# A node term moved from the softmax into the message stream, as two more columns of each head

## The diff under test

Each head of xl and xr gets two more columns, so that a row of both grows from 512 to 528. For xl they hold lin and -lin, for xr zero. The weights of the two columns are 1 and -1, so that max(lin, 0) - max(-lin, 0) = lin joins the score in the reduce. A chunk now has 264 columns and takes a PSUM bank of its own, three banks in turn: four gathers and four passes of VectorE for each group in place of two of each, and the gathers run three chunks ahead in place of two groups. The prepare phase writes the wider rows and no lin_tab, and adds lin to the score of the self loops. The softmax loads no lin_b, takes a plain maximum of the scores, and ScalarE reads the scores themselves; a score buffer is free again once the exponential has read it.

```diff
+HX = HEADS * (HD + 2)
...
-                eng.tensor_copy(xlr[:, k, :], plr[:, :]).then_inc(xlr_ready, 1)
-                eng.wait_ge(xlr_ready, i + 1)
+                heads = xlr[:, k, :].rearrange("p (a w) -> p a w", w=HD + 2)
+                both = plr[:, :].rearrange("p (a d) -> p a d", d=HD)
+                if i < 2:
+                    step(eng.memset(heads[:, HEADS:2 * HEADS, HD:HD + 2], 0.0))
+                step(eng.tensor_copy(heads[:, :, 0:HD], both))
+                step(eng.tensor_tensor(prod_l[:, :].rearrange("p (h d) -> p h d", d=HD), heads[:, 0:HEADS, 0:HD],
+                                       att_lin[:, :].rearrange("p (h d) -> p h d", d=HD), ALU.mult))
+                step(eng.tensor_reduce(lin[:, :], prod_l[:, :].rearrange("p (h d) -> p h d", h=HEADS), AX.X, ALU.add))
+                eng.tensor_copy(heads[:, 0:HEADS, HD], lin[:, :])
+                eng.tensor_scalar(heads[:, 0:HEADS, HD + 1], lin[:, :], -1.0, None, ALU.mult).then_inc(xlr_ready, 1)
                 if i >= 1:
                     eng.wait_ge(self_ready, i)
-                    eng.wait_ge(lin_ready, i)
-                eng.tensor_tensor(msg[:, :], xlr[:, k, 0:HID], xlr[:, k, HID:2 * HID], ALU.add).then_inc(self_msg, 1)
-                step(eng.tensor_tensor(prod_l[:, :], xlr[:, k, 0:HID], att_lin[:, :], ALU.mult))
+                eng.tensor_tensor(msg[:, :].rearrange("p (h d) -> p h d", d=HD), heads[:, 0:HEADS, 0:HD],
+                                  heads[:, HEADS:2 * HEADS, 0:HD], ALU.add).then_inc(self_msg, 1)
                 eng.wait_ge(self_msg, i + 1)
                 eng.scalar_tensor_tensor(out=prod[:, :], in0=msg[:, :], scalar=0.0, in1=att_b[:, :],
                                          op0=ALU.max, op1=ALU.mult).then_inc(self_act, 1)
-                eng.tensor_reduce(lin[:, i, :], prod_l[:, :].rearrange("p (h d) -> p h d", h=HEADS), AX.X, ALU.add)\
-                   .then_inc(lin_ready, 1)
                 eng.wait_ge(self_act, i + 1)
-                eng.tensor_reduce(e_self[:, i, :], prod[:, :].rearrange("p (h d) -> p h d", h=HEADS), AX.X, ALU.add)\
-                   .then_inc(self_ready, 1)
+                step(eng.tensor_reduce(e_self[:, i, :], prod[:, :].rearrange("p (h d) -> p h d", h=HEADS), AX.X, ALU.add))
+                eng.tensor_tensor(e_self[:, i, :], e_self[:, i, :], lin[:, :], ALU.add).then_inc(self_ready, 1)
...
-            def gather(g, u):
+            def gather(g, u, found, some):
+
+                here = found[CH]
+                for c in some:
+                    bank = (CH * u + c) % 3
+                    eng.wait_ge(ready, 1)
+                    eng.wait_ge(turned_hots, g + 4)
+                    eng.wait_ge(weighed, CH * g + c + 1)
+                    for t, tile in enumerate((found[c], here)):
+                        for q, part in enumerate((xlr_hi, xlr_lo)):
+                            mm = eng.matmul(msgs[:, bank * 512:bank * 512 + HX], hot_t[:, u % 2, 2 * c + t, :],
+                                            part[:, bass.ds(tile, 1), t * HX:(t + 1) * HX].rearrange("p a n -> p (a n)"),
+                                            start=(t == 0 and q == 0), stop=(t == 1 and q == 1))
+                    mm.then_inc(gathered, 1)
+
+            def accumulate(g, u, found):
...
-                accumulate(g, u)
-                if not isinstance(g, int) or g + 2 < NG:
-                    gather(g + 2, (u + 2) % U)
+                found = numbers(g)
+                gather(g, u, found, (3,))
+                accumulate(g, u, found)
+                if not isinstance(g, int) or g + 1 < NG:
+                    gather(g + 1, (u + 1) % U, numbers(g + 1), (0, 1, 2))
...
+            heads = att_b[:, :].rearrange("p (h w) -> p h w", h=HEADS)
+            step(eng.tensor_scalar(heads[:, :, 0:HD], att_in[:, :].rearrange("p (h d) -> p h d", h=HEADS), 0.8, None, ALU.mult))
+            step(eng.memset(heads[:, :, HD], 1.0))
+            step(eng.memset(heads[:, :, HD + 1], -1.0))
...
-                eng.wait_ge(gathered, 2 * g + 2)
+                eng.wait_ge(gathered, CH * g + CH)
...
+            def weigh(g, u, some):
+                for c in some:
+                    bank = (CH * u + c) % 3
+                    eng.wait_ge(ready, 1)
+                    eng.wait_ge(gathered, CH * g + c + 2 * CH + 1)
+                    if c == 0:
+                        eng.wait_ge(score_ready, g + 2)
+                    eng.scalar_tensor_tensor(out=prod[:, c * HX:(c + 1) * HX], in0=msgs[:, bank * 512:bank * 512 + HX],
+                                             scalar=0.0, in1=att_b[:, :], op0=ALU.max, op1=ALU.mult).then_inc(weighed, 1)
+
             def body(g, u, three):
-                for h in range(2):
-                    bank = (2 * u + h) % 3
-                    eng.wait_ge(ready, 1)
-                    eng.wait_ge(gathered, 2 * g + h + 5)
-                    if h == 0:
-                        eng.wait_ge(score_ready, g + 2)
-                    eng.scalar_tensor_tensor(
-                        out=prod[:, h * 512:(h + 1) * 512].rearrange("p (c d) -> p c d", c=2),
-                        in0=msgs[:, bank * 512:(bank + 1) * 512].rearrange("p (c d) -> p c d", c=2), scalar=0.0,
-                        in1=att_b[:, :].unsqueeze(1).broadcast_to([P, 2, HID]), op0=ALU.max, op1=ALU.mult)\
-                       .then_inc(weighed, 1)
-                if not isinstance(g, int) or g + 2 < NG:
-                    turn_hots(g + 2, (u + 2) % U, three[(u + 2) // 3])
+                weigh(g, u, (0, 1))
+                if not isinstance(g, int) or g + 1 < NG:
+                    turn_hots(g + 1, (u + 1) % U, three[(u + 1) // 3])
+                weigh(g, u, (2, 3))
                 eng.wait_ge(ready, 1)
-                eng.wait_ge(weighed, 2 * g + 5)
+                eng.wait_ge(weighed, CH * g + CH + 3)
                 eng.tensor_reduce(score[:, bass.ds(g * CH * HEADS, CH * HEADS)],
-                                  prod[:, :].rearrange("p (a d) -> p a d", d=HD), AX.X, ALU.add).then_inc(score_ready, 1)
+                                  prod[:, :].rearrange("p (a w) -> p a w", w=HD + 2), AX.X, ALU.add).then_inc(score_ready, 1)
...
-                    eng.wait_ge(topped, half((q - 2) * HEADS + HEADS - 1, d) + 1)
+                    eng.wait_ge(prob_ready, half((q - 2) * HEADS + HEADS - 1, d) + 1)
                 eng.dma_start(scores[:, t % 4, :], s_tab[t * P * NPAD:(t + 1) * P * NPAD, :]
                               .rearrange("(p s) h -> p (s h)", p=P)).then_inc(scores_in[t % 4], 16)
-                if t == 0:
-                    eng.dma_start(lin_b[:, :, :], lin_tab.rearrange("h n -> (h n)").partition_broadcast(P)).then_inc(lin_in, 16)
                 if t == 1:
-                    eng.dma_start(landed, xlr_tab.rearrange("(t p) n -> p t n", p=P)[:, :, 0:HID]).then_inc(xl_in, 16)
+                    eng.dma_start(landed, xlr_tab.rearrange("(t p) n -> p t n", p=P)[:, :, 0:HX]).then_inc(xl_in, 16)
...
+                    if n >= HEADS:
+                        eng.wait_ge(turned, half(n - HEADS, d) + 1)
+                    eng.activation(prob[:, d, h, :], scores[:, t % 4, :].rearrange("p (s h) -> p h s", h=HEADS)[:, h, :], ACT.Exp,
+                                   bias=low[:, t, h:h + 1])\
                        .then_inc(prob_ready, 1)
 
...
-                    eng.wait_ge(lin_in, 16)
                     eng.wait_ge(scores_in[t % 4], 16 * (t // 4 + 1))
-                    if n >= HEADS:
-                        eng.wait_ge(turned, half(n - HEADS, d) + 1)
-                    eng.tensor_tensor_reduce(prob[:, d, h, :], scores[:, t % 4, :].rearrange("p (s h) -> p h s", h=HEADS)[:, h, :],
-                                             lin_b[:, h, :], 1.0, -BIG, ALU.add, ALU.max, top[:, t, h:h + 1]).then_inc(topped, 1)
+                    eng.tensor_reduce(top[:, t, h:h + 1], scores[:, t % 4, :].rearrange("p (s h) -> p h s", h=HEADS)[:, h, :],
+                                      AX.X, ALU.max).then_inc(topped, 1)
```

More of the change, by code:

```diff
@@ L43, in prepare_phase @@
 def prepare_phase(nc, sem, x, src, dst, edge_weight, rms_w, w_down, wl, wr, att,
-                  edge_tab, base_tab, xlr_tab, lin_tab, s_tab, chunk_tab, routed, cell_row):
+                  edge_tab, base_tab, xlr_tab, s_tab, chunk_tab, routed, cell_row):
     PIECES = 4
@@ L123, in prepare_phase @@
         xdT = sb("xdT", [P, HID], F32)
-        xlr = sb("xlr", [P, 2, 2 * HID], F32)
+        xlr = sb("xlr", [P, 2, 2 * HX], F32)
         att_b = sb("att_b", [P, HID], F32)
@@ L127, in prepare_phase @@
         att_lin = sb("att_lin", [P, HID], F32)
-        lin = sb("lin", [P, NT, HEADS], F32)
+        lin = sb("lin", [P, HEADS], F32)
         tp = ps("tp", [P, D])
@@ L196, in prepare_phase @@
         self_ready = sem("pr_self_ready")
-        lin_ready = sem("pr_lin_ready")
         tabs_out = [sem(f"pr_tabs_out{k}") for k in range(2)]
@@ L243, in _ @@
```

(83 more changed lines are left out.)

## The program it belongs to

```python
xl = (x @ Wl).reshape(n, H, D)
xr = (x @ Wr).reshape(n, H, D)
msg = xl[src] + xr[dst]
act = jnp.where(msg > 0, msg, NEG_SLOPE * msg)   # NEG_SLOPE = 0.2
e = jnp.einsum('ehd,hd->eh', act, att)
m = jax.ops.segment_max(e, dst, num_segments=n)
p = jnp.exp(e - m[dst])
denom = jax.ops.segment_sum(p, dst, num_segments=n)
alpha = p / (denom[dst] + 1e-16)
out = jax.ops.segment_sum(alpha[..., None] * xl[src], dst, num_segments=n)
```

## The kernel as it stood

| | |
|---|---|
| time, median of 3 runs | 2962.99 us (2960.12 to 2963.01) |
| time of the profiled execution | 2959.53 us |
| span of the profiled execution | 2957.7 us |
| last scatter of the score phase starts | 1194.4 us |
| last score reduce of the stream starts | 1046.8 us |
| first score reduce of the stream starts | 539.2 us |
| first operation of the softmax on VectorE | 1222.0 us |
| last operation of the softmax | 1442.1 us |
| TensorE (PE) busy over the span | 2240.9 us (76%) |
| VectorE (DVE) busy | 1601.1 us (54%) |
| GpSimd (POOL) busy | 716.9 us (24%) |

### One profiled run, no edit

How to read it: one execution, slowest core, us unless ns; L and a number is a source line. 1 busy time by engine, 2 the same in 40 slices (tenths; PEclk the granted TensorE clock), 3 DMA queues, 4 the chain that set the end, 5 groups by cost and what they waited for, 6 DMA issues and landing times. The chain is left out here.

```text
span 2957.7 us, 37422 instructions
## 1 busy us (share of the span) xinstructions
PE 2240.9 (76%) x11213; PEld 1840.3 (62%) x11218; DVE 1601.1 (54%) x2551; ACT 613.9 (21%) x1180; POOL 716.9 (24%) x683
## 2 busy tenths in 40 slices
PE   5877774688888870177659899789997979775967
PEld 4155553677777770166547788677885858664846
DVE  6766663899999920388562411325223642334257
ACT  0033332222222200133231300213001110204021
POOL 1688400377777767200000000000000000000000
PEclk9998896899999965588889999899998989887979
DMA  1333314222222240632263611326213642552154
GB/s 45 88 97 122 107 50 37 86 58 58 56 58 58 55 147 2 267 128 114 82 217 115 206 64 50 148 108 224 86 71 135 227 171 85 194 185 87 50 210 176
DMA packets 125945, 334.44 MB, mean 113 GB/s; under 512 B 39418, under 2 KB 47149, under 8 KB 124433
## 3 DMA queue, kind: packets, MB, share of 16 engines
q1 hardware_dynamic: 105081, 329.13, 32.3%
q0 software_dynamic: 19328, 1.44, 1.1%
q10 hardware_dynamic: 1440, 2.62, 0.2%
HBM read 231.96 MB, written 100.98 MB: 113 GB/s over the span
## 5 line engine op out<-in xcount | busy, mean ns | idle before, releaser
L772 POOL DMA_INDIRECT s_tab<-sc_score,sc_pair_i x444 | 481.3, 1084 | 189.7 <-issue 131.7
L844 PE MATMUL sc_msgs<-sc_xlr_hi,sc_hot_t 128*128 x888 | 231.6, 298 | 64.8 <-issue 35.5
L413 PE MATMUL pr_late<-pr_hot_c,pr_parts 128*128 128x444 f32 x640 | 184.3, 444 | 91.3 <-DVE pr_parts L562 80.6
L295 POOL DMA_INDIRECT edge_tab<-pr_record,pr_slot_i x160 | 197.5, 1234 | 126.6 <-DVE pr_slot_i L533 78.2
L413 PEld LDWEIGHTS pr_late<-pr_hot_c,pr_parts 128*128 128x128 f32 x640 | 142.8, 234 | 135.1 <-DVE pr_parts L562 123.6
L844 PEld LDWEIGHTS sc_msgs<-sc_xlr_hi,sc_hot_t 128*128 128x128 f32 x888 | 169.1, 190 | 83.5 <-issue 83.5
L844 PE MATMUL sc_msgs<-sc_xlr_lo,sc_hot_t 128*128 x888 | 220.4, 283 | 0.0
L792 ACT ACTIVATE sc_hot_w<-sc_hot,sc_weight 128x128 f32<-128x128 f32 x444 | 142.0, 390 | 377.1 <-DVE sc_hot L938 377.1
L1147 PE MATMUL so_turn<-so_ident,so_prob 128*128 128x128 f32 x400 | 64.8, 333 | 192.5 <-ACT so_prob L1114 137.4
L1451 PE MATMUL g_acc<-g_right_hi,g_left_hi 128*128 128x512 f32 x400 | 163.1, 408 | 49.8 <-DVE g_right_lo L1536 29.7
L1451 PE MATMUL x_acc<-x_right_hi,x_left_hi 128*128 128x512 f32 x480 | 189.9, 396 | 13.6 <-DVE x_right_lo L1536 10.6
(11 more groups left out here) (331 smaller groups left out, 4716.4 us busy)
## 6 DMA issues: line engine op xcount, KB each, us to landing
sc_rows<-row_tab SPq DMA_DIRECT2D x111, 256.0 KB, 3.3
s_tab<-pr_empty SPq DMA_DIRECT2D x10, 2560.0 KB, 10.7
so_scores<-s_tab SPq DMA_DIRECT2D x10, 2560.0 KB, 10.3
m_left_in<-adj_tab SPq DMA_DIRECT2D x20, 640.0 KB, 4.2
g_left_in<-adj_tab SPq DMA_DIRECT2D x20, 640.0 KB, 5.8
mean<-m_y SPq DMA_DIRECT2D x20, 512.0 KB, 3.0
x_row_in<-x SPq DMA_DIRECT2D x20, 512.0 KB, 6.0
x<-x_y SPq DMA_DIRECT2D x20, 512.0 KB, 2.9
```

The source lines that it names most:

```text
L295: eng.indirect_dma_start(edge_tab, bass.IndirectOffsetOnAxis(ap=slot_i[:, 0, c:c + 1], axis=0), record[:, c, :], None).then_inc(scattered[ ...
L413: mm = eng.matmul(late[:, k * 512:k * 512 + NC], parts[:, b, k, :], hot_c[:, b, :], start=(r == 0), stop=(r == NT * RT - 1))
L772: eng.indirect_dma_start(s_tab, bass.IndirectOffsetOnAxis(ap=pair_i[:, c:c + 1], axis=0), score[:, c * HEADS:(c + 1) * HEADS], None).then_ ...
L844: mm = eng.matmul(msgs[:, at:at + HID], hot_t[:, k, 2 * c + t, :], part[:, bass.ds(tile, 1), t * HID:(t + 1) * HID].rearrange("p a n -> p ...
```

## A guess before measuring

VectorE was taken to bound the score loop and softmax, GpSimd's scatters the end of the score stage. Score +4, preparation +8 and softmax -42 sum to -30 us: 2933 us, range 2912 to 2960.

## Timing with the edit

The kernel now needs 2.2% more time.

The changed kernel takes 3026.1 us (median; 3021.16 to 3031.17) beside 2961.58 us for the kernel before in the same rounds: a ratio of 1.0218, 95% interval 1.0199 to 1.0237. It is about 64 us slower. The span of the profiled execution goes from 2957.7 to 3029.4 us, by 71.7 us.

| stage, us | before | after | difference |
|---|---|---|---|
| prepare, to the first operation of the score phase | 509.0 | 497.7 | -11.3 |
| score phase, to the start of its last scatter | 685.4 | 754.6 | +69.2 |
| from there to the first operation of the softmax | 12.4 | 12.4 | 0.0 |
| softmax, to the first operation of the dense phases | 239.0 | 249.6 | +10.6 |
| dense phases | 1512.0 | 1515.1 | +3.1 |

The account below looks back on a forecast made before the run.

Parts of the forecast that it names:

- The scatters hide the longer stream: Score phase: four GpSimd scatters at 1.41 us, 5.6 us, outlast a 5.1 us group; only +4 us reach the stage's end.
- The length of a group: Score stream on VectorE: from about 4.6 to about 5.1 us a group, 40 to 65 us over 111 groups.
- a tighter hand-over: Score stream, between TensorE and VectorE: with it the passes' 38 us become an expected 40 to 65 us.
- Its strongest other side: Score stream: three banks in turn make a 6.2 us group, stage some 45 us later, 2978 us; chance of slower 0.09.
- Prepare, +8 us: Preparation: three tiny operations and five waits more on VectorE, about 0.8 us a tile, ten times, as TensorE waits there.
- Softmax, -42 us: Softmax: 40 plain maximums at 1474 for 2518 ns give 42 us, the load 5 to 8; TensorE takes up part.
- The broadcast load that went: Softmax: the node term's load in front of the first fused add and maximum goes, saving 5 to 8 us.

## Afterwards

### Why the prediction was wrong

The forecast was 30 us faster, and the kernel is about 64 us slower. The main cause is that GpSimd's indirect scatters do not keep a pace of their own. A scatter that is issued while VectorE compares two inputs in SBUF, for the one-hots of the edge counts, is held until the comparison is over, and the build of the gathers' one-hots, a comparison with one input, holds it too. That ties the scatters to the groups of the stream, mostly three for each, and the change made the usual group 5.1 us long in place of 4.4. The scatters were busy for 538.8 us in place of 481.3: of the growth, 37 us came under the comparison of two inputs (84.4 us beyond 0.96 us a scatter, before 47.0) and 26 us under the other build (27.9, before 2.1), less some 6 us of small holds that went. The last scatter started 69.2 us later after the start of the phase. With the comparisons of two inputs alone replaced by reduces of the same length (the edge counts left out) the groups stayed at 5.13 us, but the scatters were busy for 438.1 us and the kernel took 2975.4 us in place of 3026.1 (9.5 and 64.5 us over their own runs of the kernel before).

**"The scatters hide the longer stream" failed.** The prediction took 1.41 us for a scatter beside the stream, 1.28 us behind it, and reckoned that four of them, 5.6 us, outlast a group of 5.1 us, so that at most 4 us reach the end. The 1.41 us is an average over a tie: before the change the usual group let three scatters through in 4.45 us, one of them held for 1.53 us in place of 0.96. After it, the three took 5.13 us, one of them 1.96 and one 1.30. Three in 5.13 us are 1.71 us each, and no 1.41. The kernel before with nothing but a reduce of 0.46 us more in each group took 3004.1 us beside 2965.8, where hiding would have given 0 to 7 us. And the changed kernel with a reduce of 0.33 us more in each group, which leaves the group as long and brings the build 0.25 us nearer to the comparison, took 2991.9 us in place of 3026.1, as a fourth scatter now often slips in ahead of the comparison.

The Trainium skill, in "SBUF — State Buffer", section "Who interferes with whom", says that a VectorE instruction with two SBUF inputs contends with a GpSimd instruction that reads SBUF, and one with a single input outside the two-port modes does not. The runs here agree: the scatter, whose indices lie in SBUF, took around 2 us against 0.96 when issued under the comparison of two inputs, and 0.96 us under nearly all of the reduces. The build with one input in SBUF held scatters as well (1.27 us in the middle one); whether it ran in a two-port mode, no trace here shows. The same section says that `tensor_tensor` was not seen to stall a DMA that GpSimd issues; these runs show an indirect one that it does stall.

**The length of a group: its first term right, the whole too short.** The prediction added 0.35 us for four passes out of PSUM in place of two, and some more for a tighter hand-over, to an average of 4.6 us: 5.1 us a group and 40 to 65 us for the stream. The passes did cost 0.35 us more (4 x 426 ns against 2 x 679). But the average group took 5.7 us. The usual one went from 4.4 to 5.1, and the nine in which a node tile is finished went from 6.8 to about 11.4 us: TensorE waits there for VectorE to empty the accumulator (4.5 to 4.6 us in each), and VectorE then for TensorE's gathers (4.24 us in one). That fewer gathers ahead are the reason is likely, but wasn't tried. TensorE's granted clock also fell to 0.50 in each of the nine, in or right behind this wait, where before the change it had been 1.00 all through the stream. The first to the last reduce took 627.7 us, before 507.6: 120 us more. The nine did the scatters no harm, as 7 to 9 of them went through in each; it is the usual groups that slowed them. Nor was it VectorE's passes alone that set the usual group: VectorE was busy for about 4.7 of its 5.1 us, and 0.33 us more work for it left the group at 5.13 us.

**Its strongest other side was wrong in size and in kind.** It had TensorE and VectorE wait for each other over three banks, a group of 6.2 us, slower than four scatters, and 2978 us. The two do wait for each other in the nine long groups, and the group averaged 5.7 us; but the waits for scores grew by only 15 us (32.2 in place of 16.8), the scatters themselves got slower, and the time was 3026 us.

**Prepare, +8 us: the chain was right, a term was missed.** The prediction reckoned 0.8 us more on VectorE in each of ten tiles. The last tile's copy on VectorE starts 10.8 us later, and 9.3 and 4.7 us later in the two other kernels with the same preparation. But the phase ends 11.3 us earlier (496.4 and 491.6 us in those two, in place of 509.0). Before, the four stores of the node term, issued at 481.3 us, were the last thing ahead of the end of the phase, and the next phase began at 509.0 us; without them it began 5 us after the last store of the self scores was issued, at 497.7 us. The prediction put nothing on these stores. That their landing made up the gap is read from the two traces; it wasn't put to a run of its own.

**Softmax, -42 us: failed, it costs about 10 us.** The prediction took a plain maximum over 1280 columns to cost what a multiply over 1280 columns does, 1474 ns. It took 2451 ns, and the fused operation had taken 2518. What both have in common, and the multiply has not, is that they read the scores of one head with a step of 16 bytes; that the step is the reason is read from the traces, as no run took it away. The exponential, which used to read what the fused operation had written side by side, now reads with that step too and went from 1355 to 2615 ns. VectorE's reciprocals wait longer for ScalarE (53.8 us in place of 34.2), and TensorE's sums now wait for it too (8.7 us, before nothing). The broadcast load that went gave its 6 us, as forecast: the first maximum starts 9.1 us after the phase does, before 15.3. The new softmax alone in the kernel before took 2975.0 us beside 2965.8. The Trainium skill, in "Advanced Engine Details and Errata", section "Memory Cachelines", says that SBUF has lines of 16 bytes and that a stream with a different line for every element pays a penalty. The traces agree: 1.25 us for a reduce over 1056 columns side by side, 2.45 us for one over 1280 with that step.

### What to carry to other kernels

- Before a slower stage is called hidden behind a queue of GpSimd's DMA issues, look at the timeline of one period: if some issues are longer than the rest and start under the same VectorE instruction, the queue is tied to that instruction, and its average pace holds only for that period.
- Where an operation falls against another engine's can matter more than how long it is: here 0.33 us of idle work in each group made a kernel 34 us faster.
- When an operation is made simpler, ask whether arithmetic or the step of its reads set its time, and who now reads with that step.

### What the runs showed of the hardware

- An indirect scatter on GpSimd takes 0.96 us alone and 1.7 to 2.1 us when it is issued just after two VectorE comparisons of 512 columns begin (changed kernel, up to 0.5 us after). It ended about 0.84 us after the comparisons did, wherever in them it had begun. One that started 0.3 us or more ahead of them took its 0.96 us in every run; nearer ones mostly did too, but in the kernel before with a reduce added some that started 0.05 to 0.2 us ahead took 2.2 to 2.3 us. Scatters issued under the `tensor_scalar` from f16 to fp32r (1024 columns, 0.74 us) were held likewise, until 0.84 us after its end: 1.27 us in the middle one of 97 in the changed kernel. Under the reduce of the scores it took 0.95 to 0.97 us, and under copies of 1280 or 1024 columns out of PSUM 0.95 or 0.96 us (changed kernel).
- TensorE's granted clock was 1.00 through the stream of the kernel before, and 0.50 for 3 to 7 us in each of the nine long groups of the changed kernel, in or right behind an idle time of 4.5 to 4.6 us.
- ScalarE's exponential over 1280 columns took 2615 ns where it read with a step of 16 bytes, and 1355 ns side by side.
